# Loading the gate and up weights of the first two chunks from ScalarE's queue instead of SyncE's

### What does this kernel compute?

```python
x = x + 0.5 * ffn(layernorm(x))          # x: (16, 512, 256) f32
x = x + attention(layernorm(x))          # one head, rope, D = 256
x = x + 0.5 * ffn(layernorm(x))

def ffn(x):                              # w_gate, w_up: (768, 256) int32, w_down: (256, 768) int32
    gate = einsum('bsd,hd->bsh', x, w_gate / 127)
    up = einsum('bsd,hd->bsh', x, w_up / 127)
    return einsum('bsh,dh->bsd', silu(gate) * up, w_down / 127)
```

### Which lines change?

The two loads leave SyncE's list, and ScalarE issues them ahead of its first wait. The source, the destination, the size and the semaphores stay the same. ScalarE's table load and all its other steps keep their order behind them, and SyncE issues its remaining loads in the same order as before.

```diff
@@ load_all, SyncE
                 load_x(0, 0)
                 load_x(0, 1)
-                load_gate_up(0)
-                load_gate_up(1)
                 load_x(1, 0)
                 load_gate_up(2)
                 load_gate_up(3)
@@ ScalarE
+            for h in range(2):
+                act.dma_start(gate_up_int[:, h], w_gate_up[:, h]).then_inc(gate_up_loaded[h], 16)
             act.wait_ge(made, 4)
             open_table(0, ACT.Silu)
             both_runs(act, "scalar", program)
```

### What does the profiler show before the change?

One profiled execution on the slowest core, in us unless ns is written; L12 is line 12 of the kernel. 1 busy time (PEld: TensorE's weight loads), 2 busy tenths in 40 slices (PEclk: granted clock), 3 DMA queues, 4 the chain that ended last, 5 costly groups with the idle time before them and its releaser, 6 DMA issues.

```text
span 133.5 us, 2194 instructions; the slowest of 8 cores (132.5 to 133.5 us)
## 1 busy us (share of the span) xinstructions
PE 125.1 (94%) x794; PEld 110.7 (83%) x794; DVE 88.7 (66%) x227; ACT 72.6 (54%) x144; POOL 64.6 (48%) x75
## 2 busy tenths in 40 slices
PE   5969999999999999999997989999999899999990
PEld 5958885998888899779787778888999799999980
DVE  0388794884665867988896886867979167354321
ACT  4037999975889135055541284637376631977300
POOL 2222295329899859715326349303358002467510
PEclk9999999999999999999999999999999999999998
DMA  4899960000000000000000000000000000300022
GB/s 136 150 336 279 356 202 0 0 2 2 0 5 0 0 0 0 0 0 5 0 0 0 0 2 5 0 0 0 0 0 0 5 0 0 157 0 5 0 79 79
DMA packets 3033, 6.02 MB, mean 45 GB/s; under 512 B 592, under 2 KB 720, under 8 KB 3024
## 3 DMA queue, kind: packets, MB, share of 16 engines
q1 hardware_dynamic: 3024, 5.90, 14.5%
HBM read 4.85 MB, written 1.05 MB: 44 GB/s over the span
## 4 chain that ended last, share of the span: by engine, by line


## 5 line engine op out<-in xcount | busy, mean ns | idle before, releaser
L444 POOL TENSOR_TENSOR hid_lo<-hid,hid_hi 128x512 fp32r<-128x512 f32 (+1 forms) x28 | 29.2, 1060 | 22.7 <-ACT hid_hi L534 22.7
L667 DVE TENSOR_TENSOR hid<-gated,up_ps 128x512 f32<-128x512 f32 (+1 forms) x30 | 17.4, 580 | 11.8 <-PE up_ps L760 6.9
L432 POOL TENSOR_TENSOR rstd<-var_eps,minus_half 128x2 f32<-128x2 f32 x12 | 9.4, 785 | 30.4 <-DVE var_eps L627 30.4
L760 PE MATMUL gate_ps<-xt_hi,gate_up_hi 128*128 128x512 f32 (+1 forms) x62 | 17.0, 356 | 0.3 <-ACT xt_hi L513 0.3
L525 ACT ACTIVATE gated<-gate_ps 128x512 f32<-128x512 f32 (+1 forms) x24 | 11.7, 489 | 10.2 <-PE gate_ps L760 9.5
L760 PE MATMUL gate_ps<-xt_lo,gate_up_hi 128*128 128x512 f32 (+1 forms) x62 | 16.5, 347 | 0.0
L760 PE MATMUL up_ps<-xt_hi,gate_up_hi 128*128 128x512 f32 (+1 forms) x62 | 16.2, 342 | 0.0
L760 PE MATMUL up_ps<-xt_lo,gate_up_hi 128*128 128x512 f32 (+1 forms) x62 | 16.1, 342 | 0.0
L534 ACT ACTIVATE hid_hi<-hid 128x512 fp32r<-128x512 f32 (+1 forms) x30 | 15.8, 540 | 0.3 <-DVE hid L667 0.3
L621 DVE BATCH_NORM_STATS2 bn<-resid 128x6 f32<-128x256 f32 x24 | 9.0, 417 | 5.7 <-DMA resid<-x 5.5
L760 PEld LDWEIGHTS gate_ps<-xt_lo,gate_up_hi 128*128 128x128 f32 x62 | 10.6, 189 | 1.9 <-DVE xt_lo L650 0.4
(11 more groups left out here) (133 smaller groups left out, 337.9 us busy)
## 6 DMA issues: line engine op xcount, KB each, us to landing
gate_up_int<-gate_up SPq DMA_DIRECT2D x6, 256.0 KB, 7.0
resid<-x SPq DMA_DIRECT2D x4, 256.0 KB, 5.8
turned_qk<-down SPq DMA_DIRECT2D x1, 768.0 KB, 9.8
cross<-qkv SPq DMA_DIRECT2D x2, 256.0 KB, 10.0
rope_sb<-rope SPq DMA_DIRECT2D x1, 512.0 KB, 10.0
out<-resid SPq DMA_DIRECT2D x1, 512.0 KB, 2.6
out<-resid SPq DMA_DIRECT2D x2, 256.0 KB, 2.0
prob<-qkv SPq DMA_DIRECT2D x1, 256.0 KB, 10.4
```

Source lines behind the costliest of these rows:

```text
L432: nc.gpsimd.tensor_tensor(rstd[:, half], var_eps[:, half], minus_half[:], ALU.pow).then_inc(rstd_ready, 1)
L444: nc.gpsimd.tensor_tensor(hid_tile(hid_lo, m), hid[:, m % 3, tokens], hid_tile(hid_hi, m).bitcast(F32), ALU.subtract).then_inc(hid_lo_read ...
L667: nc.vector.tensor_tensor(hid[:, m % 3, tokens], gated[:, m % 2, tokens], up_ps[m % 2][:, tokens], ALU.mult).then_inc(hid_ready, 1)
L760: product = nc.tensor.matmul(out, lhs_t, rhs, start=(first and n == 0), stop=(last and n == len(terms) - 1))
```

### How fast was the old version?

| | |
|---|---|
| time, median of 3 runs | 135.07 us (134.93 to 135.34) |
| time of the profiled execution | 135.39 us |
| its span, slowest core (core 2) | 133.5 us |
| spans of cores 0 to 7 | 132.7, 132.5, 133.5, 132.6, 132.7, 132.8, 133.3, 132.7 us |
| busy on core 2: TensorE, VectorE, ScalarE, GpSimd | 94%, 66%, 54%, 48% |
| longest waits of TensorE on core 2 | 1.6 us at the start, 1.1 us for the first normalised half, 0.7 us |

### What did the forecast say?

Chunk 0's first product bounds the kernel, waiting for x on core 2 and weights on core 6. Core 2 gains 0.3 to 0.8 us, about 0.5 us off 135.07: 134.55 us, 8 in 10 between 133.8 and 135.5 us.

### Did it help?

Run time went up by 3.0%.

The changed kernel takes 139.12 us (138.69 to 139.58, 5 runs) against 135.07 us: ratio 1.0297, 95% interval 1.0273 to 1.0321. It is slower by 4.05 us, on the other side of the forecast 134.55 us. Each time is the median of all executions, while ratios and intervals leave out the few that fell into a slower state of the chip.

The account below looks back on a forecast made before the run.

Parts of the forecast that it names:

- what bounds the start: Before chunk 0's first product: its start, 9.68 us on core 2, moves the end one for one; the rest takes 123.8 us.
- the weights would land earlier: Chunk 0's weights on core 6: landing near 6 us instead of 8.29 us, so core 6 starts up to 1.5 us earlier.
- the step that set the sign: DMA between 4 and 5 us: a second queue fills the 51 GB/s hole, and x on core 2 gains 0.3 to 0.8 us.
- the way to the slower side: Start loads: queues share evenly, x's second half lands about 7.4 instead of 6.62 us, kernel 135.85 us; slower by over 0.3%: 0.22.
- ScalarE's own cost: At the start on ScalarE: the issues and later table load cost nothing, since ScalarE idles for 5.16 us there.

### Why was the prediction wrong?

**The main cause.** The two halves of x that the kernel waits for first lost their place at the head of the loads. Before the change they were issued ahead of everything, in the only queue; after it, ScalarE issues its first 256 KB of weights at the same moment, 0.74 us, and another 256 KB right behind. The kernel went from 135.07 to 139.12 us. Averaged over the cores, VectorE takes up the second half of x at 8.0 us instead of 5.1 us. With no second queue, but SyncE issuing weights, x, weights, x, the second half was equally late, 8.0 us, and the kernel took 140.33 us; with 512 KB of other data in ScalarE's queue the kernel took 139.36 us; with only 32 KB of weights there it took 135.46 us, as before. With the weights issued from ScalarE's queue only once x had landed, the second half of x was back at 5.1 us. It is the bytes issued ahead of or beside x that cost, not the queue and hardly their kind.

**Right: what bounds the start.** The prediction said that TensorE runs without a gap from chunk 0's first product on, so that its start sets the end. It moved from 9.68 to 13.21 us between the slowest cores, and the rest took 123.8 and 124.1 us. The rest was not fixed where the clock fell, as told below. It was also right that the weights would land earlier: on core 6 at 5.94 instead of 8.29 us. This bought nothing, because x came later than the weights had been.

**Wrong: the step that set the sign.** The prediction read 51 GB/s between 4 and 5 us, on core 2, as room that a second queue would fill, and let x gain 0.3 to 0.8 us from it. The room was filled, but not for x. In that microsecond the eight cores moved 218 GB/s on average with the change, against 53 before (core 2: 260 against 51). Between 2 and 4 us, where x had been ahead of everything, all loads together ran at 211 GB/s on average instead of 253, and a part of that went to weights: on core 4 the two microseconds moved 0.34 MB instead of 0.51 MB, and 0.16 MB of it was weights. By 7 us the cores had moved 1.13 MB on average, against 1.06 MB. So the total hardly rose, while the order changed, and x waited for bytes that had stood behind it. Nor was all of the low figure room: the DMA engines were busy for 0.43 of that microsecond on core 2 and for 0.64 on core 4, at 51 and 59 GB/s. The Trainium skill says in "DMA: Bandwidth & Descriptors", section "Issuing engines are not separate DMA queues", that transfers from ScalarE, SyncE and GpSimd run on the same 16 DMA engines and interleave, and that several issuers save only issue time. The traces agree: with the change the first half of x and the weights of chunk 0 are taken up within 0.2 us of each other on every core.

**Too small: the way to the slower side.** The prediction named sharing as its strongest rival, at 135.85 us, with the second half of x at about 7.4 us. The mechanism was this one; its size was not. It took for a bound the time at which weights behind x had landed before. With everything issued at once the spread between cores grew: the second half was taken up between 6.65 and 9.31 us, against 4.45 to 6.62 us before, and the slowest core sets the time. That term is 9.31 - 6.62 = 2.69 us instead of 0.8 us.

**Left out: the clock.** While x was late, TensorE ran out of transposes and idled for 3.03 us on core 4; its granted clock then stood at half, 1.2 GHz, from 11 us until after 14 us, over the turns of x and the first products of chunk 0. The stretch from the statistics of the second half to that product grew by 0.84 us and the remainder by 0.3 us. On core 6 part of the loss lay behind the first product: that came 1.99 us later than before the change, while the span grew by 3.4 us, as the rest took 125.25 instead of 123.84 us. With 14 more transposes at the start of the changed kernel, x as late as before that edit, the kernel took 138.44 us (ratio to the kernel before the change 1.0231, against 1.0297 for the change), so 0.7 of the 3.0 percentage points of loss came back. There core 6 kept a clock of 0.999 and its rest took 124.05 us.

**Right: ScalarE's own cost.** Its table load moved from 0.73 to 1.66 us and nobody waited for it.

**Still open.** Why the first packets are slow on some cores and not on others, why fewer bytes moved between 2 and 4 us with the change, and why weights, x, weights, x in one queue took 1.2 us more than the change. In what stage a load that is issued late in the second queue is held back was not tried either.

### What carries over to other kernels?

At the start of a kernel, the transfer that the first dependent chain waits for should be issued first, with the other loads behind it in the same queue. Moving those to another engine's queue puts them beside it and takes its bandwidth; holding them back until it has landed cost this kernel 10 us. Before counting a low GB/s figure as a gain, ask which transfer would move in it, and look at the DMA share of the same window: engines that are busy with few bytes are no room. And where a wait grows, look at what TensorE's granted clock did behind it, and price that too.

### What did the runs show of the hardware?

- A load issued late in an otherwise unused queue did not start at once. With ScalarE's loads held back until x had landed, the first packets of its queue moved after 11 us on core 3, over 5 us after their issue at 5.58 us (between 4.2 and 6 us on the eight cores), and the kernel took 145.38 us. The Trainium skill says in "DMA: Bandwidth & Descriptors", section "Queues, rings and completion order", that each DMA engine takes turns, packet by packet, between the queues it has work for. The first loads of the two queues, issued at 0.74 us with the change and taken up within 0.2 us of each other, agree with that. In the 5 us without a packet no such turns are seen, and there the measurement decides; whether the DMA engines had the late loads by then no run shows.
- The gap after which the clock fell was not the same on all cores of the changed kernel: core 0 kept a clock of 1.000 after 2.65 us of idle TensorE, core 5 had 0.987 after 1.77 us.
